# A DLRM tower in f32r parts: pair weights as one table, W loaded in place, and some of its copies on PE

## The diff under test

`kernel()` lays the pair weights, the context weights and the bias out on the host as W_pairs, 128 x 7 x 512, and one DMA loads it; before, 73 small DMAs scattered them into a zeroed tile. All blocks of W_top1 are loaded at once into the storage of w_lo, where the subtraction then writes, so the 16 staging slots and their waits are gone. Every fourth copy of a block to PSUM (c = 3, 7, ..., 23) is done by PE as an f32 matmul with the identity, placed in the order of tile 0's transposes; DVE keeps c = 1, 5, ..., 25 and ACT the even ones. The copies rotate over five PSUM banks where there were four. The ring of gathered rows has 27 slots where it had 14. x_full has a tile of its own and is zeroed at the start.

```diff
-    RING = 14
+    RING = F
...
+    W_BANKS = 5
...
         w_lo = sb("w_lo", [P, F, H1], f32r)
+        w_raw = sb("w_raw", [P, F, H1], f32, at=home["w_lo"])
...
         def w_ps(c):
-            if c == F - 2:
-                return h1_ps[1][:, :]
             if c == F - 1:
                 return tp_ps[(NQ - 2) % 2][:, :, :].rearrange("p q b -> p (q b)")
-            return gram_ps[:, 512 * (c % 4):512 * (c % 4) + H1]
+            if c % W_BANKS == W_BANKS - 1 or c == F - 2:
+                return h1_ps[1][:, :]
+            return gram_ps[:, 512 * (c % W_BANKS):512 * (c % W_BANKS) + H1]
...
+        def w_ps_free(c):
+            return c if c == F - 2 else c - W_BANKS + 1
...
@@ sync
             for c in range(0, F, PER_DMA):
                 n = min(PER_DMA, F - c)
-                if c >= STAGE:
-                    sp.wait_ge(w_lo_ready, c + n - STAGE)
-                sp.dma_start(stage(c, n),
+                sp.dma_start(w_raw[:, c:c + n, :],
...
-            sp.wait_ge(pairs_zeroed, 1)
-            for dst, src in pair_weight_loads():
-                sp.dma_start(dst, src).then_inc(pairs_loaded, 16)
...
+            sp.dma_start(w_pairs[:, :, :], W_pairs).then_inc(pairs_loaded, 16)
@@ scalar
             def half_a(t, part):
                 act.wait_ge(gram_done, GP * t + part + 1)
-                if part == 0 and t == 0:
-                    act.wait_ge(w_lo_ready, F - 2)
@@ vector
-                if c % 2 == 1:
-                    dve.wait_ge(w_sem(c), w_count(c))
-                    if c >= 4:
-                        dve.wait_ge(w_lo_ready, c - 3)
-                    nc.vector.tensor_copy(w_ps(c), stage(c)[:, 0, :]).then_inc(w_copied, 1)
-                    dve.wait_ge(w_copied, c // 2 + 1)
+                if c % 4 == 1:
+                    dve.wait_ge(w_sem(c), 16)
+                    if c >= W_BANKS:
+                        dve.wait_ge(w_lo_ready, w_ps_free(c))
+                    nc.vector.tensor_copy(w_ps(c), w_raw[:, c, :]).then_inc(w_copied, 1)
+                    dve.wait_ge(w_copied, c // 4 + 1)
+                if c % 4 == 3:
+                    dve.wait_ge(w_pe_copied, c // 4 + 1)
...
-            nc.vector.memset(w_pairs_s[:, :, :], 0.0).then_inc(pairs_zeroed, 1)
...
+            nc.vector.memset(x_full[:, :, :], 0.0).then_inc(x_zeroed, 1)
...
-                if t == 1:
-                    nc.vector.memset(x_full, 0.0).then_inc(x_zeroed, 1)
@@ tensor
+            def copy_w(c):
+
+                pe.wait_ge(w_sem(c), 16)
+                if c >= W_BANKS:
+                    pe.wait_ge(w_lo_ready, w_ps_free(c))
+                nc.tensor.matmul(w_ps(c), ident[:, :], w_raw[:, c, :], start=True, stop=True).then_inc(w_pe_copied, 1)
...
             for f in range(F):
                 transpose(0, f)
+                if f % 4 == 1 and f + 2 < F - 3:
+                    copy_w(f + 2)
                 if f >= 6:
                     embeddings_h1(0, f - 6, f - 5)
@@ host
+def _pair_rows(W_top1, b_top1, F, D, CTX):
...
+    out = _np.zeros((4, 32, chunks, W_top1.shape[1]), W_top1.dtype)
+    at = F * D
+    for f in range(F):
+        for g in range(f + 1, F):
+            for row, feature in ((f, g), (g, f)):
+                out[feature // chunks, row, feature % chunks] = W_top1[at]
+            at += 1
+    out[3, 0:CTX, chunks - 1] = W_top1[at:at + CTX]
+    out[3, CTX, chunks - 1] = b_top1
+    return out.reshape(128, chunks, W_top1.shape[1])
```

More of the change, by code:

```diff
@@ L3, with dlrm_tower @@
 from contextlib import ExitStack
-def dlrm_tower(nc, dense_ctx, ids, tables, W_top1, b_top1, W_top2, b_top2, W_top3, y_out):
+def dlrm_tower(nc, dense_ctx, ids, tables, W_top1, W_pairs, W_top2, b_top2, W_top3, y_out):
     f32, f32r, i32 = mybir.dt.float32, mybir.dt.float32r, mybir.dt.int32
@@ L39, in dlrm_tower @@
     assert B == NT * P and D == P and CTX < ROWS and H1 == 512 and H2 == 256 and F == 4 * CI - 1 and F <= ROWS
[L40 to L46, removed]
     def quad_features(q):
@@ L52, in dlrm_tower @@
     with ctx:
-        sizes = [("w_hi", F * H1), ("w_lo", F * H1), ("e", 2 * P * ROWS), ("wp", 2 * CI * WP), ("x", 2 * CI * P),
-                 ("y", NG * GM), ("stage_a", STAGE_A * H1), ("w2", HC * H2), ("rows", RING * D), ("ident", P),
+        sizes = [("w_hi", F * H1), ("w_lo", F * H1), ("e", 2 * P * ROWS), ("wp", 2 * CI * H1), ("x", 2 * CI * P),
+                 ("y", NG * GM), ("x_full", CI * P), ("h1T", H1), ("h2T", MC * P), ("y_row", P), ("w2", HC * H2), ("rows", RING * D), ("ident", P),
                  ("ids_sb", NT * F), ("ctx_sb", NT * CTX), ("b2", 8), ("w3", 8)]
@@ L68, in dlrm_tower @@
         w_lo = sb("w_lo", [P, F, H1], f32r)
+        w_raw = sb("w_raw", [P, F, H1], f32, at=home["w_lo"])
         e = sb("e", [P, 2, P, ROWS], f32r)
-        wp_s = sb("wp", [P, 2, CI, WP], f32r)
-        w_pairs_s = sb("w_pairs", [P, CI, WP], f32, at=home["wp"] + 4 * CI * WP)
-        wp, w_pairs = wp_s[:, :, :, 0:H1], w_pairs_s[:, :, 0:H1]
+        wp = sb("wp", [P, 2, CI, H1], f32r)
+        w_pairs = sb("w_pairs", [P, CI, H1], f32, at=home["wp"] + 4 * CI * H1)
         x = sb("x", [P, 2, CI, P], f32r)
@@ L85, in dlrm_tower @@
         h1 = y[:, 0:H1]
[L86 to L94, removed]
+        x_full = sb("x_full", [P, CI, P], f32)
+        h1T = sb("h1T", [P, HC, P], f32)
+        h2T = sb("h2T", [P, MC, P], f32)
+        y_row = sb("y_row", [1, P], f32)[:, :]
         w2 = sb("w2", [P, HC, H2], f32)
@@ L137, in dlrm_tower @@
         rows_landed = [sem(f"rows_landed{i}") for i in range(RING)]
-        w_landed = [sem(f"w_landed{i}") for i in range(STAGE // PER_DMA)]
-        pairs_zeroed = sem("pairs_zeroed")
+        w_landed = [sem(f"w_landed{i}") for i in range(-(-F // PER_DMA))]
         pairs_loaded = sem("pairs_loaded")
@@ L143, in dlrm_tower @@
         w_copied = sem("w_copied")
+        w_pe_copied = sem("w_pe_copied")
         small_loaded = sem("small_loaded")
@@ L179, in ctx_ps @@
             return tp_ps[(t * NQ + NQ - 1) % 2][0:CTX, QF - 1, :]
-        def stage(c, n=1):
-            s = c % STAGE
-            return stage_s[:, s:s + n, :] if s < STAGE_A else stage_y[:, s - STAGE_A:s - STAGE_A + n, :]
         def w_sem(c):
-            return w_landed[c % STAGE // PER_DMA]
-        def w_count(c):
-            return 16 * (c // STAGE + 1)
+            return w_landed[c // PER_DMA]
+        def w_ps_free(c):
+            return c if c == F - 2 else c - W_BANKS + 1
         def gram_view(part, b):
@@ L201, in moves @@
                 yield to[:, :, gs, s], y_groups[ROWS * s:ROWS * s + F, gs, at:at + n].rearrange("p g c -> p c g")
[L203 to L223, removed]
         X_RUNS = [(P, 0, 3), (P, 3, CI - 1), (CTX_AT, CI - 1, CI)]
@@ L230, in run_of @@
             return part[0:partitions, c0:c1, :]
-        N_PAIR_LOADS = len(list(pair_weight_loads()))
         block = ctx.enter_context(nc.Block())
@@ L292, in split_w @@
             def split_w(c):
-                act.wait_ge(w_sem(c), w_count(c))
-                last = nc.scalar.activation(w_hi[:, c, :], stage(c)[:, 0, :], ACT.Copy)
+                act.wait_ge(w_sem(c), 16)
+                last = nc.scalar.activation(w_hi[:, c, :], w_raw[:, c, :], ACT.Copy)
                 if c % 2 == 0:
@@ L297, in split_w @@
                         act.wait_ge(e_lo_ready, NQ - 1)
-                    elif c >= 4:
-                        act.wait_ge(w_lo_ready, c - 3)
-                    last = nc.scalar.activation(w_ps(c), stage(c)[:, 0, :], ACT.Copy)
+                    elif c >= W_BANKS:
+                        act.wait_ge(w_lo_ready, w_ps_free(c))
+                    last = nc.scalar.activation(w_ps(c), w_raw[:, c, :], ACT.Copy)
                 last.then_inc(w_hi_ready, 1)
@@ L353, in split_wp @@
             def split_wp():
-                act.wait_ge(pairs_loaded, 16 * N_PAIR_LOADS)
+                act.wait_ge(pairs_loaded, 16)
                 for c in range(CI):
@@ L620, in gram @@
                         pe.wait_ge(pads_ready, 3)
-                        pe.wait_ge(w_lo_ready, F - 2)
+                        pe.wait_ge(w_lo_ready, F - 3)
                     if t >= 1:
@@ L824 @@
 _TABLES = [f"tbl_{f}" for f in range(27)]
-_INS = ["dense_ctx", "ids"] + _TABLES + ["W_top1", "b_top1", "W_top2", "b_top2", "W_top3"]
+_INS = ["dense_ctx", "ids"] + _TABLES + ["W_top1", "W_pairs", "W_top2", "b_top2", "W_top3"]
+def _pair_rows(W_top1, b_top1, F, D, CTX):
+    import numpy as _np
+    chunks = -(-(F + 1) // 4)
+    out = _np.zeros((4, 32, chunks, W_top1.shape[1]), W_top1.dtype)
[8 more added lines that the diff above has]
+    return out.reshape(128, chunks, W_top1.shape[1])
 def kernel(**inputs):
@@ L836 @@
     arrays, aps = {}, {}
+    inputs["W_pairs"] = _pair_rows(_np.asarray(inputs["W_top1"]), _np.asarray(inputs["b_top1"]), len(_TABLES),
+                                   inputs["tbl_0"].shape[1], inputs["dense_ctx"].shape[1])
     for name in _INS:
@@ L842 @@
                        kind="ExternalOutput").ap()
```

(2 more changed lines are left out.)

## The program it belongs to

```python
e = stack([tbl_f[ids[:, f]] for f in range(27)], axis=1)      # (512, 27, 128)
pairs = einsum('bfd,bgd->bfg', e, e)[:, triu_i, triu_j]       # (512, 351)
h = concatenate([e.reshape(512, -1), pairs, dense_ctx], 1)    # (512, 3823)
h = maximum(h @ W_top1 + b_top1, 0)                           # W_top1 (3823, 512)
h = maximum(h @ W_top2 + b_top2, 0)                           # W_top2 (512, 256)
y = h @ W_top3                                                # W_top3 (256, 1)
```

## The kernel as it stood

| what | value |
| --- | --- |
| three runs, median | 178.24 us (177.90 to 178.25) |
| profiled execution | 177.88 us, its span 176.1 us |
| PE busy | 150.8 us, 86% of the span |
| DVE, ACT busy | 115.1 us, 102.6 us |
| POOL busy | 107.4 us, of it 108 gathers 103.5 us |
| PE waiting for gathered rows, 0 to 70 us | 16.9 us |
| gathers started from 0 to 40 us | 30 |
| PE busy from 0 to 40 us | 23.0 us |
| PE busy from 60 to 80 us | 20.0 us |
| granted clock of PE, 30 to 35 and 35 to 40 us | 0.85 and 0.81 |

### One profiled run, no edit

One profiled execution on the slowest core, in us unless ns is written; L12 is line 12 of the kernel. 1 busy time (PEld: TensorE's weight loads), 2 busy tenths in 40 slices (PEclk: granted clock), 3 DMA queues, 4 the chain that ended last, 5 costly groups with the idle time before them and its releaser, 6 DMA issues.

```text
span 176.1 us, 2327 instructions
## 1 busy us (share of the span) xinstructions
PE 150.8 (86%) x765; PEld 133.9 (76%) x765; DVE 115.1 (65%) x206; ACT 102.6 (58%) x196; POOL 107.4 (61%) x122
## 2 busy tenths in 40 slices
PE   0125995698787899998999999999999999999894
PEld 0013874486676899897989898999898989899892
DVE  6748999778977979523576774055866743669421
ACT  2348989099369979033698362335984624475201
POOL 4777777777777777777777777776777600033000
PEclk9999999889999999999999999999999999999999
DMA  4999999423333611212122221212121200000000
GB/s 127 296 375 373 363 322 185 110 79 83 92 94 97 180 47 45 63 45 60 50 54 53 55 55 49 57 48 62 35 59 49 59 0 0 0 0 0 4 0 0
DMA packets 10373, 16.40 MB, mean 93 GB/s; under 512 B 3942, under 2 KB 4458, under 8 KB 10361
## 3 DMA queue, kind: packets, MB, share of 16 engines
q1 hardware_dynamic: 6905, 9.17, 16.8%
q0 software_dynamic: 3456, 7.08, 15.0%
HBM read 16.24 MB, written 0.00 MB: 92 GB/s over the span
## 4 chain that ended last, share of the span: by engine, by line
PE 59%; ACT 11%; DMA 9%; DVE 8%; POOL 7%; issue 6%; ACTq 0%; DVEq 0%
PE h_ps L610 11%; PE h_ps L611 9%; PE h_ps L612 9%; DMA rows<-in_tbl,ids_sb 8%; POOL rows L279 7%; PE gram_ps L639 5%; ACT stage_a L339 5%; PE tp_ps L587 5%; PE gram_ps L713 3%; PE h_ps L656 3%; PE h_ps L655 3%; PE h_ps L654 3%; DVE y L454 3%; ACT y L329 2%; DVE stage_a L462 2%
## 5 line engine op out<-in xcount | busy, mean ns | idle before, releaser
L279 POOL DMA_INDIRECT rows<-in_tbl,ids_sb x108 | 103.5, 958 | 34.8 <-issue 30.2
L610 PE MATMUL h_ps<-w_hi,e 128*128 128x512 f32 x108 | 53.7, 497 | 0.0
L442 DVE TENSOR_TENSOR e<-tp_ps,e 128x512 fp32r<-128x512 f32 (+1 forms) x28 | 31.8, 1150 | 21.9 <-ACT e L311 21.6
L611 PE MATMUL h_ps<-w_lo,e 128*128 128x512 f32 x108 | 44.1, 409 | 0.0
L612 PE MATMUL h_ps<-w_hi,e 128*128 128x512 f32 x108 | 43.8, 406 | 0.0
L311 ACT ACTIVATE e<-tp_ps 128x512 fp32r<-128x512 f32 (+1 forms) x28 | 28.9, 1065 | 16.7 <-PE tp_ps L587 13.3
L587 PE MATMUL tp_ps<-ident,rows 128*128 128x128 f32 x108 | 21.9, 295 | 17.9 <-DMA rows<-in_tbl,ids_sb 16.9
L610 PEld LDWEIGHTS h_ps<-w_hi,e 128*128 128x128 f32 x108 | 32.9, 305 | 1.6 <-issue 0.6
L611 PEld LDWEIGHTS h_ps<-w_lo,e 128*128 128x128 f32 x108 | 33.8, 313 | 0.0
L612 PEld LDWEIGHTS h_ps<-w_hi,e 128*128 128x128 f32 x108 | 33.0, 306 | 0.6
L587 PEld LDWEIGHTS tp_ps<-ident,rows 128*128 128x128 f32 x108 | 14.0, 145 | 24.2 <-DMA rows<-in_tbl,ids_sb 11.2
(11 more groups left out here) (68 smaller groups left out, 136.3 us busy)
## 6 DMA issues: line engine op xcount, KB each, us to landing
stage_a<-in_W_top SPq DMA_DIRECT2D x10, 512.0 KB, 6.8
rows<-in_tbl,ids_sb POOLq DMA_INDIRECT x108, 2.6
y<-in_W_top SPq DMA_DIRECT2D x3, 512.0 KB, 11.6
w<-in_W_top SPq DMA_DIRECT2D x1, 512.0 KB
w_pairs<-in_W_top SPq DMA_DIRECT2D x11, 28.0 KB
w_pairs<-in_W_top SPq DMA_DIRECT2D x11, 24.0 KB
y<-in_W_top SPq DMA_DIRECT2D x1, 256.0 KB, 5.4
w_pairs<-in_W_top SPq DMA_DIRECT2D x5, 12.0 KB
```

What stands on the lines that cost most here:

```text
L279: nc.gpsimd.indirect_dma_start(rows[:, n % RING, :], None, tables[f], bass.IndirectOffsetOnAxis(ids_sb[:, t, f:f + 1], 0)).then_inc(rows_l ...
L442: nc.vector.tensor_tensor(features(1, fs[0], fs[-1] + 1), tp_ps[k % 2][:, 0:len(fs), :], features(0, fs[0], fs[-1] + 1), ALU.subtract).the ...
L610: nc.tensor.matmul(out, hi, w_hi[:, f, :], start=f == 0, stop=False)
L611: nc.tensor.matmul(out, hi, w_lo[:, f, :], start=False, stop=False)
```

## A guess before measuring

W's splitting on ACT and DVE and POOL's row gathers bound the stretch; most of a 3 to 4 us lead is lost at the gathers, leaving 178.24 - 0.6 = 177.6 us, 8 times in 10 between 176.4 and 178.6.

## On the chip

New time over old: 0.9974, so close to no change.

Over 42 timed executions each, the kernel before takes 178.07 us (median; 177.69 to 179.26) and the changed one 177.95 us (177.19 to 183.58). The ratio is 0.9974, with a 95% interval of 0.9964 to 0.9985, so the change makes the kernel faster by 0.46 us of 178.07. (17 of the 42 executions of the changed kernel and none of the kernel before took 182 to 184 us, at a granted clock of 0.98 to 0.99 over the span; why is open, as none of them was profiled, the ratio and the times of the experiments leave such executions out, and the median of the other 25 is 177.68 us.)

The account below looks back on a forecast made before the run.

Parts of the forecast that it names:

- POOL issues one gather per 1.25 us and PE meets them at tile 1's sixth quad: Row gathers on POOL: pace of one per 1.25 us left alone; PE already reaches tile 1's sixth quad as rows land.
- the Gram stage starts 3 to 4 us earlier: Tile 0: relieved ACT and DVE let the Gram stage start 3 to 4 us earlier, most lost about 20 us later.
- the forecast had 38.2: Tile 0's last gather: issued near 35.4, about 2.5 us to landing, so its transpose could run near 38.2.
- PE would come to the quad at about 65 us and wait: Tile 1's sixth quad: PE, at 68.23 before, would come at about 65 and wait for rows.
- the quad's last gather (number 51) starts at 65.26 and its rows land at 67.8, 0.5 us sooner than before: Last row of tile 1's sixth quad: issued at 65.26 instead of 65.79, landing at 67.8 instead of 68.3.
- allowed 0.3 us for a long gather: POOL before tile 1's sixth quad: the long gather at 64.21 may keep 0.3 us of the gain.
- about 0.6 us is left at the end: From tile 1's sixth quad to the end: nearly saturated PE moves up by what remains, 178.24 - 0.6 = 177.6 us.
- the residual of 0.5 us: Rows of tile 1's sixth quad: 68.3 minus 67.8 leaves 0.5 us, or about 0.7 with the slack at the transpose.
- waits for gathers between 58 and 68 us lower the clock: Strongest way to end slower: PE's granted clock falls, matmuls run longer, 178.9 us; slower by over 0.2%: 0.15.

## Review

### Why the small gain was foreseen, and which steps of the forecast missed

The main cause of the measured outcome: the change lets PE reach the sixth quad of tile 1 about 1.5 us sooner (66.69 against 68.23 us), and PE then waits there for gathered rows, whose pace the change doesn't touch; the fourth row of the quad was transposed at 68.64. Only 0.46 us reached the end. Leaving out three gathers of tile 1 brought the changed kernel from 177.68 to 176.46 us and did nothing measurable for the kernel before (178.07 and 178.22). So the lead was real, it was worth about 1.2 us more than it paid, and the gathers took that part. The profiled executions of the two kernels and their six variants agree: in the five where the quad's four transposes ran through, the span ended 107.7 to 107.9 us after their start, and in the three where PE waited for the fourth row, 107.5 us after the fourth transpose. So the end moves with that quad.

Point by point:

- Forecast: POOL issues one gather per 1.25 us and PE meets them at tile 1's sixth quad. Right. Gathers ran at 0.94 us and 0.30 us of issue, before and after, and the chain that ended last runs along POOL for 27% of the span in the changed kernel, against 7% before.
- Forecast: the Gram stage starts 3 to 4 us earlier. This step failed. The first Gram part moved by 1.0 us, from 44.74 to 43.74. The forecast counted when the last row of tile 0 could land and left out PE's own queue, where every transpose has three matmuls behind it. PE was busy for 5.00 of 5 us from 35 to 40 us, and the last transpose ran at 40.90 where the forecast had 38.2. The copies on PE are part of it, at 1.02 us each: with them back on DVE the stage started at 43.22. On ACT, the splits and copies of the last blocks of W still stood ahead of the last embedding split, at 41.95.
- Forecast: PE would come to the quad at about 65 us and wait. It came at 66.69, for the same reason, and waited. Since the wait absorbed either lead, this error cost the forecast nothing.
- Forecast: the quad's last gather (number 51) starts at 65.26 and its rows land at 67.8, 0.5 us sooner than before. This sum was off, and the start missed. From number 30 at 39.19, 21 gathers at 1.25 us lead to 65.44 and not 65.26, which leaves 0.35 us to the 65.79 of before: just what that kernel's long gather (1.27 us in place of 0.94) had cost. In the changed kernel the gather started at 65.53, took 1.44 us, and its row was transposed at 68.64. The forecast had allowed 0.3 us for a long gather. The length goes with DVE's subtractions of the pair weights, which ran beside it: with the pair weights' split one place later it started at 65.37, took 0.95 us, the transpose ran at 67.91 and the time was 177.36 us.
- Forecast: about 0.6 us is left at the end. It was 0.46 us, by the ratio 0.9974, but this closeness is in part luck. The two profiled executions have equal spans (176.1 us), and the fourth transpose ran at 68.64 against about 68.6 before, so the residual of 0.5 us that the forecast read between the rows isn't what they show. Where the 0.46 us comes from is shown only in part; some of it goes with the clock. Of 38 executions of the kernel before that were timed beside the experiments, the six with a granted clock of 1.00 had a median of 177.86 us, the 16 with 0.99 one of 178.04 and the 14 with 0.981 one of 178.6 us. The executions of the changed kernel at 1.00 had 177.69 us, and those at 0.99 had 177.63; none at 0.981 is among those compared. It would fit that before, PE arrived just with the rows and any lost clock went to the end, while now it has 1.5 us in hand. One profile bears on this directly: with the ring of gathered rows back at 14 slots, PE's clock was 0.50 from 48 to 52 us, PE came to the quad at 68.18, and the execution still took 177.72 us.
- Forecast, as the way to end slower: waits for gathers between 58 and 68 us lower the clock. In the profiled execution they didn't; the granted clock was 1.00 in all these stretches. The lowered clock of before (0.85 from 30 to 35 us and 0.81 from 35 to 40) is gone from it together with the starvation ahead of it.

Of the parts, the pair weights as one table, alone in the kernel before, gave nothing (178.03 us, ratio 0.9994), and its first Gram part started at 45.05. That load alone brought the landing of gathers issued from 34 to 40 us from 6.2 to 2.8 us; for those issued from 28 to 34 us it stayed at 6.1 (6.0 before, 4.4 in the changed kernel), and PE waited for rows for 16.9 us up to 45 us, as before, against 12.2 us in the changed kernel. The copies on PE gave nothing either: back on DVE, the kernel took 177.32 us. With the ring back at 14 the Gram stage still started at 43.78. What is left for the 1.0 us at the Gram stage is the load of all of W at once into its own place, with the five banks. This was concluded by elimination; W in place alone wasn't run. The other 0.5 us of PE's lead goes with the zeroing of x_full, which took DVE 0.81 us at 48.23 in the kernel before and let PE wait 0.48 us for DVE at 49.74; it is at the start now. That is read from the two traces and wasn't run alone.

On the long gather, the Trainium skill ("SBUF — State Buffer", section "SBUF: two separate sides") says that DVE and GpSimd share a pair of SBUF ports under an exclusive lock, which a DVE operation with two SBUF inputs takes only against a GpSimd operation that reads SBUF. The same section says that the descriptors of a DMA issued from GpSimd cannot be written while DVE runs an operation in a 2-port mode. The traces agree as far as they go: beside seven subtractions with both inputs in SBUF, one gather took 1.44 us in the changed kernel and 4.55 us with the split moved (66.62 to 71.17, where the subtractions ran from 66.04 to 70.35), while with the split moved a gather at 64.12, beside a subtraction that reads PSUM (63.36 to 64.54), took 0.94. They don't show which of the two rules is at work, and not every gather is held: the one that followed in the changed kernel, at 67.27, ran beside the same subtractions in 0.94 us.

### What to carry to other kernels

When a change speeds up one stage, follow the next stages for a supplier whose pace it leaves alone, and count when its next items arrive; the lead survives only up to the first item that PE would now wait for. Count an engine's own queue before saying how early it can reach that point. To price such a meeting point, thin out the supply in both kernels: if only one of them gets faster, it is the one that waits. And compare the profiles: if the stretch behind the meeting point is as long in all of them, the meeting point sets the end.

### What the runs showed of the hardware

A gather's time on POOL is not fixed. It was 0.94 to 0.97 us nearly always. Beside DVE's seven subtractions of the pair weights (both inputs in SBUF, 4.3 to 4.4 us in all) one gather in each of the eight profiles took 1.10 to 1.46 or 4.15 to 4.55 us, and beside the three subtractions of x (both inputs in SBUF as well) some took 1.00 to 1.29. What decides between the short and the long hold isn't shown: one that started 0.69 us after the first of the seven took 1.44 us (65.53 against 64.84, in the changed kernel), one that started 0.68 us after it took 4.46 (66.90 against 66.22, with the ring at 14). As an estimate, had the gather that PE waits for in the changed kernel been the one of 4.46 us, its row would have come 3 us later, and the end with it.

An f32 matmul of 128x512 with the identity, as a copy to PSUM, shows as two matmuls, 1.02 to 1.03 us together from 21 us on and 1.92 us at 11 and 15 us. DVE copies the same block in 0.69 us.
